# A decoder layer on one core: K by V of a head pair as one product, and feed forward's opening moved into cross attention's last three steps

## What was changed

K by V is formed for two heads at once, 128 weight columns by 130 moving columns, instead of one 64x65 product for each head; the two off-diagonal quarters are left unread, and DVE copies the diagonal ones from their new places. In cross attention the unrolled tail begins one step earlier. The turns of the last block's Q and K, feed forward's turns of x, the turns of its first weights and the groups of feed forward's steps 0 and 1 are ordered anew among the last three cross attention steps, on PE, ACT and DVE; three of the K turns go through another PSUM bank, the loads of the first packed weights begin four K turns earlier, and step 1 behind the tail falls away, being in it.

```diff
         def k_by_v(n, p):
             pe.wait_ge(kv_copied, done(n))
             pe.wait_ge(kvm_placed, done(n - 1))
-            for h in range(HG):
-                mm = pe.matmul(kvm_ps[HD * (h % 2):HD * (h % 2 + 1), h // 2 * AUG:(h // 2 + 1) * AUG],
-                               k_rows[p][:, h * HD:(h + 1) * HD], v_rows[p][:, h, :], start=True, stop=True)
+            for j in range(PAIRS):
+                mm = pe.matmul(kvm_ps[:, j * 2 * AUG:(j + 1) * 2 * AUG], k_rows[p][:, j * P:(j + 1) * P],
+                               v_rows[p][:, 2 * j:2 * j + 2, :].rearrange("p h e -> p (h e)"), start=True, stop=True)
             mm.then_inc(kvm_done, 1)
...
-                                      kvm_ps[at, 0:PAIRS * AUG].rearrange("p (j e) -> p j e", j=PAIRS))
+                                      kvm_ps[at, 0:PAIRS * 2 * AUG].rearrange("p (j e) -> p j e", j=PAIRS)
+                                      [:, :, AUG * e:AUG * (e + 1)])
...
-        LAST = range(2 + 2 * LOOPS, NB - 1)
+        LAST = range(2 + 2 * LOOPS, NB - 2)
...
     def tensor_tail(self, pe, ffn):
         b = self.NB - 1
+        a, z = b - 1, b - 2
+        self.logits(pe, a, 0, 3)
+        self.logits_t(pe, z, 1, 2)
+        self.weigh_values(pe, z, 1, 1)
+        self.turn_last_q(pe, 0)
+        self.turn_last_k(pe, 0)
+        ffn.turn_scales(pe)
...
+        ffn.turn_x(pe, 0)
+        self.logits(pe, b, 1, 1)
+        self.weigh_values(pe, z, 1, 3)
+        self.turn_last_q(pe, 2)
...
+        self.project_out(pe, a, (2, 3))
+        ffn.group(pe, 0, 4)
+        self.turn_out(pe, b, 0)
+        ffn.turn_down(pe, 1)
+        ffn.group(pe, 0, 5)
...
+        ffn.start_step(pe, 1)
+        ffn.group(pe, 1, 0)
+        ffn.group(pe, 1, 1)
         self.turn_out(pe, b, 1)
-        ffn.group(pe, 0, 4)
-        ffn.turn_down(pe, 1)
+        ffn.turn_gate_up(pe, 2)
+        for q in range(2, 5):
+            ffn.group(pe, 1, q)
         self.turn_attn(pe, b, False)
+        ffn.turn_down(pe, 2)
         for q in range(5, 8):
-            ffn.group(pe, 0, q)
+            ffn.group(pe, 1, q)
         self.project_out(pe, b, range(4))
...
-        self.early = done(4 * x.shape[1] - 1)
+        self.early = done(4 * x.shape[1] - 5)
...
         def _(pe):
-            self.tensor_step(pe, 1)
             pe.wait_ge(self.attention.measured, NB)
             for n in range(2, STEPS):
                 self.tensor_step(pe, n)
```

More of the change, by code:

```diff
@@ L819, in turn_k, with turn_last_q, turn_last_k, turn_slots @@
         self.turn_slots(pe, self.slots["k"][p], j).then_inc(self.k_turned, 1)
-    def turn_slots(self, pe, slots, j):
+    def turn_last_q(self, pe, j):
+        m = self.NB - 1
+        pe.wait_ge(self.q_lo, done(m))
+        if j == 0:
+            pe.wait_ge(self.k_cols_done, done(4 * m - 1))
+        elif j == 1:
+            pe.wait_ge(self.max_copied, done(m - 1))
+        else:
+            pe.wait_ge(self.q_cols_done, done(4 * m + j - 1))
+        self.turn_slots(pe, self.slots["q"][m % 2], j).then_inc(self.q_turned, 1)
+    def turn_last_k(self, pe, j):
+        m = self.NB - 1
+        pe.wait_ge(self.k_lo, done(m))
+        if j == 0:
+            pe.wait_ge(self.q_copied, done(m))
+            pe.wait_ge(self.added, done(m - 3))
+        elif j < 3:
+            pe.wait_ge(self.k_cols_done, done(4 * m + j - 1))
+        else:
+            pe.wait_ge(self.q_cols_done, done(4 * m + j))
+        self.turn_slots(pe, self.slots["k"][m % 2], j, self.ps_x if j < 3 else self.ps_s).then_inc(self.k_turned, 1)
+    def turn_slots(self, pe, slots, j, bank=None):
+        bank = self.ps_s if bank is None else bank
         for i in range(4):
             t = 4 * j + i
-            mm = pe.transpose(self.ps_s[:, i * P:(i + 1) * P].bitcast(F32R),
+            mm = pe.transpose(bank[:, i * P:(i + 1) * P].bitcast(F32R),
                               slots[:, 2 * t:2 * t + 2, :].rearrange("p h s -> p (h s)"), self.ident_r[:, :])
@@ L845, in turn_max @@
         pe.wait_ge(self.max_lo, done(m))
-        pe.wait_ge(self.k_cols_done, done(4 * m + 4 if turn else 4 * m + 3))
+        if isinstance(m, int) and m == self.NB - 2:
+            pe.wait_ge(self.q_cols_done, done(4 * m + 4))
+        else:
+            pe.wait_ge(self.k_cols_done, done(4 * m + 4 if turn else 4 * m + 3))
         pe.transpose(self.ps_s[:, 0:P].bitcast(F32R), self.max_turn[:, :], self.ident_r[:, :]).then_inc(self.max_turned, 1)
@@ L1015, in copy_k_cols @@
     def copy_k_cols(self, act, m, p, j):
+        bank = self.ps_x if isinstance(m, int) and m == self.NB - 1 and j < 3 else self.ps_s
         act.wait_ge(self.k_turned, done(4 * m + j))
         act.wait_ge(self.logits_t_done, done(4 * m - 8 + j))
-        act.activation(self.k_cols[p][:, 4 * j:4 * j + 4, :], self.ps_s[:, :].rearrange("p (i t) -> p i t", i=4),
+        act.activation(self.k_cols[p][:, 4 * j:4 * j + 4, :], bank[:, :].rearrange("p (i t) -> p i t", i=4),
                        ACT.Copy).then_inc(self.k_cols_done, 1)
@@ L1339, in _ @@
                     place_max(i * 2 + p, p)
-            for m in range(NB - 4, NB - 1):
+            for m in range(NB - 4, NB - 2):
                 place_max(m, m % 2)
             self.after.first_loads(sp)
-            place_max(NB - 1, 1)
+            for m in range(NB - 2, NB):
+                place_max(m, m % 2)
         @block.gpsimd
@@ L1434, in tensor_tail @@
         b = self.NB - 1
-        self.logits(pe, b, 1, 3)
[L1436 to L1441, removed]
-        self.turn_max(pe, b, False)
[L1443 to L1446, removed]
-        self.logits_t(pe, b, 1, 0)
@@ new lines, in tensor_tail @@
+        self.weigh_values(pe, z, 1, 1)
+        self.turn_last_q(pe, 0)
+        self.turn_last_k(pe, 0)
+        ffn.turn_scales(pe)
+        self.turn_out(pe, z, 0)
+        self.logits_t(pe, z, 1, 3)
+        self.logits(pe, b, 1, 0)
+        self.weigh_values(pe, z, 1, 2)
+        self.turn_max(pe, a, True)
+        self.turn_last_q(pe, 1)
+        self.turn_last_k(pe, 1)
+        ffn.turn_x(pe, 0)
+        self.logits(pe, b, 1, 1)
+        self.weigh_values(pe, z, 1, 3)
+        self.turn_last_q(pe, 2)
@@ new lines, in tensor_tail @@
+        pe.wait_ge(ffn.ln.lo_done, 1)
+        self.project_v(pe, b, 1, 0, False)
+        self.turn_last_k(pe, 2)
+        self.project_v(pe, b, 1, 1, False)
+        self.turn_out(pe, z, 1)
+        self.logits_t(pe, a, 0, 0)
+        self.logits(pe, b, 1, 2)
+        pe.wait_ge(self.k_cols_done, done(4 * b + 2))
+        self.turn_attn(pe, z, False)
+        self.turn_last_q(pe, 3)
+        self.logits_t(pe, a, 0, 1)
+        self.weigh_values(pe, a, 0, 0)
+        self.project_out(pe, z, (0,))
@@ new lines, in tensor_tail @@
+        self.turn_last_k(pe, 3)
+        self.project_out(pe, z, (1,))
+        ffn.turn_x(pe, 1)
+        self.project_out(pe, z, (2, 3))
+        self.logits(pe, b, 1, 3)
+        self.logits_t(pe, a, 0, 2)
+        self.weigh_values(pe, a, 0, 1)
+        ffn.turn_x(pe, 2)
+        self.turn_out(pe, a, 0)
+        self.logits_t(pe, a, 0, 3)
+        self.weigh_values(pe, a, 0, 2)
+        self.turn_max(pe, b, False)
+        ffn.turn_x(pe, 3)
+        self.weigh_values(pe, a, 0, 3)
+        ffn.turn_gate_up(pe, 0)
@@ L1460, in tensor_tail @@
+        self.turn_out(pe, a, 1)
+        ffn.turn_down(pe, 0)
+        self.logits_t(pe, b, 1, 0)
         ffn.start_step(pe, 0)
@@ L1462, in tensor_tail @@
         ffn.group(pe, 0, 1)
-        self.weigh_values(pe, b, 1, 2)
-        self.logits_t(pe, b, 1, 3)
-        self.weigh_values(pe, b, 1, 3)
+        self.turn_attn(pe, a, False)
         ffn.turn_gate_up(pe, 1)
+        self.logits_t(pe, b, 1, 1)
+        self.weigh_values(pe, b, 1, 0)
         ffn.group(pe, 0, 2)
         ffn.group(pe, 0, 3)
+        self.project_out(pe, a, (0, 1))
+        self.logits_t(pe, b, 1, 2)
+        self.weigh_values(pe, b, 1, 1)
+        self.project_out(pe, a, (2, 3))
[3 more added lines that the diff above has]
+        ffn.group(pe, 0, 5)
+        self.logits_t(pe, b, 1, 3)
+        self.weigh_values(pe, b, 1, 2)
+        ffn.group(pe, 0, 6)
+        ffn.group(pe, 0, 7)
+        self.weigh_values(pe, b, 1, 3)
+        ffn.start_step(pe, 1)
+        ffn.group(pe, 1, 0)
+        ffn.group(pe, 1, 1)
         self.turn_out(pe, b, 1)
-        ffn.group(pe, 0, 4)
-        ffn.turn_down(pe, 1)
+        ffn.turn_gate_up(pe, 2)
+        for q in range(2, 5):
+            ffn.group(pe, 1, q)
         self.turn_attn(pe, b, False)
+        ffn.turn_down(pe, 2)
         for q in range(5, 8):
-            ffn.group(pe, 0, q)
+            ffn.group(pe, 1, q)
         self.project_out(pe, b, range(4))
@@ L1478, in scalar_tail @@
         b = self.NB - 1
-        self.exponential(act, b - 1, 2)
-        self.copy_out(act, b - 1, 0)
-        ffn.copy_scales(act)
-        self.exponential(act, b - 1, 3)
+        a, z = b - 1, b - 2
+        self.exponential(act, z, 2)
+        self.copy_out(act, z, 0)
```

(138 more changed lines are left out.)

## The computation

```python
x = x + linear_attention(layernorm(x))     # q,k = relu(h@Wq), relu(h@Wk); kv = k^T v per head
                                           # out = (q @ kv) / clip(q . sum(k), 1e-6), then @ Wo + bo
x = x + cross_attention(layernorm(x), ctx) # rotary q and k, softmax(q k^T / 4) v, then @ Wout + bout
x = x + feed_forward(layernorm(x))         # y = (silu(gate) * up) @ w_down^T ; y / rms(y)
```

## Baseline

| what | value |
|---|---|
| median of 3 runs | 1603.66 us (1602.37 to 1606.92) |
| profiled execution, its own time | 1602.77 us |
| its span | 1600.9 us, 26734 instructions |
| PE busy | 1538.6 us (96%), 9822 matmul records |
| PEld / DVE / ACT / POOL busy | 1220.8 / 818.7 / 595.0 / 464.6 us |
| mean granted PE clock | 0.984 |
| chain that ended last | PE 90%, DVE 3%, ACT 3%, issue 2%, POOL 1% |

### One profiled run, no edit

How to read it: one execution, slowest core, us unless ns; L and a number is a source line. 1 busy time by engine, 2 the same in 40 slices (tenths; PEclk the granted TensorE clock), 3 DMA queues, 4 the chain that set the end, 5 groups by cost and what they waited for, 6 DMA issues and landing times.

```text
span 1600.9 us, 26734 instructions
## 1 busy us (share of the span) xinstructions
PE 1538.6 (96%) x9822; PEld 1220.8 (76%) x9822; DVE 818.7 (51%) x1778; ACT 595.0 (37%) x1143; POOL 464.6 (29%) x319
## 2 busy tenths in 40 slices
PE   7999999999999999999999879999999889999997
PEld 5878877778777788777788657777777656788886
DVE  5543333333333334233334676666664598677765
ACT  4322121121112121112121246665655588544443
POOL 2532104004003030040040444444442243546443
PEclk9999999999999999999999979999999899999999
DMA  5110101001001001010000100000000000000001
GB/s 167 51 53 1 54 1 31 23 1 53 1 2 53 1 1 53 2 60 0 1 1 1 40 10 9 8 8 8 8 3 3 13 13 6 1 1 27 27 1 53
DMA packets 35299, 34.06 MB, mean 21 GB/s; under 512 B 12131, under 2 KB 27506, under 8 KB 35190
## 3 DMA queue, kind: packets, MB, share of 16 engines
q1 hardware_dynamic: 35190, 32.60, 6.4%
HBM read 27.87 MB, written 4.19 MB: 20 GB/s over the span
## 4 chain that ended last, share of the span: by engine, by line
PE 90%; DVE 3%; ACT 3%; issue 2%; POOL 1%; DMA 0%; SPq 0%; DVEq 0%; POOLq 0%; ACTq 0%
PE c_ps_g L1897 8%; PE a_kv_ps L50 7%; PE a_kv_ps L51 7%; PE a_kv_ps L52 7%; PE c_ps_y L1913 6%; PE a_num_ps L413 5%; PE a_q_ps L50 4%; PE a_q_ps L51 4%; PE a_q_ps L52 4%; PE a_last_ps L51 4%; PE a_last_ps L50 4%; PE a_last_ps L52 4%; PE b_ps_s L824 3%; PE a_kvm_ps L404 3%; PE b_ps_o L867 2%; PE b_ps_x L50 2%
## 5 line engine op out<-in xcount | busy, mean ns | idle before, releaser
L534 DVE COPY a_kv_diag<-a_kvm_ps 64x130 f32<-64x130 f32 x256 | 74.4, 291 | 473.8 <-PE a_kvm_ps L404 472.0
L1975 DVE SCALAR_TENSOR_TENSOR c_acc<-c_ps_g,c_gu_s,c_acc 128x512 f32<-128x512 f32 x264 | 191.7, 749 | 64.8 <-ACT c_acc L1949 34.0
L313 ACT ACTIVATE a_k_rows<-a_kv_ps 128x256 f32<-128x256 f32 x128 | 49.0, 383 | 400.6 <-PE a_kv_ps L52 400.6
L556 DVE TENSOR_TENSOR x<-x,a_last_ps 128x512 f32<-128x512 f32 x128 | 88.0, 687 | 54.5 <-PE a_last_ps L52 54.4
L276 POOL TENSOR_TENSOR a_odd<-raw,ones 128x1024 fp32r<-128x1024 f32 (+1 forms) x12 | 29.2, 2463 | 277.0 <-PE a_last_ps L52 277.0
L328 ACT ACTIVATE a_q_cols<-a_q_ps 128x512 f32<-128x512 f32 x64 | 38.1, 597 | 178.7 <-PE a_q_ps L52 178.7
L50 PE MATMUL a_kv_ps<-even,a_h_colsh 128*128 128x512 f32 x256 | 103.0, 402 | 0.0
L51 PE MATMUL a_kv_ps<-even,a_h_colsh 128*128 128x512 f32 x256 | 101.4, 396 | 0.0
L52 PE MATMUL a_kv_ps<-even,a_h_colsl 128*128 128x512 f32 x256 | 101.4, 396 | 0.0
L51 PE MATMUL a_kv_ps<-a_odd,a_h_colsh 128*128 128x512 f32 x256 | 99.8, 390 | 0.0
L52 PE MATMUL a_kv_ps<-a_odd,a_h_colsl 128*128 128x512 f32 x256 | 99.8, 390 | 0.0
(11 more groups left out here) (378 smaller groups left out, 3954.3 us busy)
## 6 DMA issues: line engine op xcount, KB each, us to landing
raw<-in_L_attn_Wk SPq DMA_DIRECT2D x8, 512.0 KB, 4.8
raw<-in_L_attn_Wv SPq DMA_DIRECT2D x8, 512.0 KB, 6.3
raw<-in_L_attn_Wq SPq DMA_DIRECT2D x8, 512.0 KB, 3.8
raw<-in_L_attn_Wo SPq DMA_DIRECT2D x8, 512.0 KB, 7.0
x<-in_x SPq DMA_DIRECT2D x3, 1024.0 KB, 11.2
out_x<-x SPq DMA_DIRECT2D x3, 1024.0 KB, 4.2
normed<-in_ctx SPq DMA_DIRECT2D x16, 128.0 KB, 2.1
raw<-in_L_xattn_Wq SPq DMA_DIRECT2D x1, 1024.0 KB, 5.5
```

The costliest lines, as they stand in the source:

```text
L534: ins = dve.tensor_copy(kv_diag[p][at, :, AUG * e:AUG * (e + 1)], kvm_ps[at, 0:PAIRS * AUG].rearrange("p (j e) -> p j e", j=PAIRS))
L556: dve.tensor_tensor(x[:, b, :], x[:, b, :], y_ps[:, :], ALU.add).then_inc(y_added, 1)
L1975: dve.scalar_tensor_tensor(acc, self.psum("group", n, q), self.gu_s[:, a, n % self.C, k:k + 1], acc, ALU.mult, ALU.add).then_inc(self.summ ...
```

## Forecast, written ahead of the run

The prediction took the PE alone to bound linear attention, through its chain of waits. From 1603.7 us it took 16 us there and 11 us at the end of cross attention, giving 1576.7 us, range 1562 to 1592.

## Timing with the edit

Run time went down by 1.6%.

| what | before | after |
|---|---|---|
| median | 1604.08 us (1602.37 to 1606.92) | 1582.02 us (1578.46 to 1583.93) |
| ratio | | 0.9843, 95% interval 0.9822 to 0.9864 |
| span of the profiled execution | 1600.9 us | 1582.1 us |
| PE busy | 1538.6 us, 9822 records | 1520.3 us, 9310 records |
| PEld busy | 1220.8 us | 1248.1 us |

The account below looks back on a forecast made before the run.

Parts of the forecast that it names:

- The first term: Linear attention: K by V and numerators take 0.90 us a step against 1.03, 128 times; 16 us less taken.
- the second: End of cross attention: independent PE work over three steps fills part of 13.2 us idle; half taken, 11 us less.
- The prediction's rival: Linear attention: late loads stay, K by V takes 0.65 us, not 0.38; about 1628 us; chance of slower 0.09.

## Afterwards

### Why the prediction was right

The prediction was 1576.7 us, made of 16 us less in linear attention and 11 us less at the end of cross attention; 1582.02 us was measured, within its range of 1562 to 1592. The first term came for the reason given; the second was a guess of half the loss seen there, and with nothing for it at all the sum, 1587.7 us, would have been in the range too.

**The main cause: the PE no longer goes from the whole array to half arrays and back, 128 times.** Before, each of a step's four K by V products used 64 of the array's 128 columns; the numerators behind them use all. With K by V alone changed the kernel took 1587.74 us against 1605.64, ratio 0.9895. The prediction said that K by V itself would grow from 0.38 to 0.45 us, that the numerators behind it would lose the 0.2 us that they stood in the chain of waits beyond their streaming, and that 0.13 us a step are left. The chain of the kernel after shows just that, 0.45 + 0.45 us, and linear attention is 16.1 us shorter between its first and last numerators. That the switch is the reason was argued from the late loads in the trace; two kernels show it. With half arrays and the pair's 130 columns the late first load (0.37 us of idle) and the long numerators (0.64 us) were back and the time was 1626.7 us; with the whole array and as many records as before (eight) no load came late and the numerators took 0.50 us. That kernel was slow as well, 1632.13 us, but for another reason: eight loads of 128 columns made K by V 0.84 us.

The sums agree as well. Half arrays in pairs stream faster: twice the columns cost them 0.60 - 0.38 = 0.22 us, so the 65 columns of before streamed in some 0.22 us, half of the 0.45 that the whole array needs. But of the 1.03 us before, 0.22 + 0.45 are streaming and 0.36 the way into half arrays and out. The change gives up 0.22 us to save 0.36. The starts of the single records bear this out. Half-array records start in pairs, 0.007 us apart; the later pairs of the kernel before follow one another by 0.059 us with 65 columns, and with 130 columns by 0.11 us, which is as far apart as single records of 130 columns on the whole array. What is longer than these distances lies at the two ends: 0.09 us before the first pair, 0.05 behind it, 0.10 before the first numerator and 0.10 behind it, 0.34 us in all, and the same with 65 and with 130 columns. The Trainium skill, page TensorEngine Tiling (Array Packing), section Tiling Modes, says that changing the tiling mode drains the engine; this trace agrees, with the 0.36 us and with a first load that waits, though no row shows the draining itself.

**The prediction's rival did not come.** It was that the late loads have nothing to do with half arrays and stay, so that K by V costs 0.27 us more a step, 1628 us. After the change the first load of K by V follows the projection's by one product's distance, 0.23 us, with no idle before it.

**The term of the tail was mis-sized: "I take half, 11 us".** The tail is the end of cross attention with feed forward's opening woven in. From the last turn (transpose) of x to the end the traces show 398.7 us before, and 398.7 with K by V alone changed; after the change it is 392.9 us, 5.8 less, and in three more traces with the changed tail (in one of them a decoding is moved) 392.6 to 393.0. The runs of the kernel with the tail changed alone say 6.7 to 13.5 us less (ratio 0.9937), which would hold the 11. More PE work spread over three steps was to fill idle time. Over this whole stretch the PE's idle time fell only from 31.2 to 28.7 us, the rest is 3.3 us less busy time, and the clock still fell. From 20 to 100 us behind that turn the PE of the changed kernel idles 14.3 us (80 less its 18.17 + 13.43 + 19.31 + 14.79 us); before, the same stretch had 16.3 (80 less 16.89 + 17.47 + 15.13 + 14.20). Most of the idle time moved, to waits that DVE and ACT end: in the timeline of the kernel after (start, us, what, idle before it and what ended it),

```profile
1236.42 0.62 PE L1932 MATMUL c_ps_g<-c_ident_b,raw 128*128 128x128 bf16 x8 [2.43 <-DVE even L2020]
1245.28 1.01 PE L1932 MATMUL c_ps_g<-c_ident_b,raw 128*128 128x128 bf16 x8 [2.61 <-ACT raw L1914]
1274.68 1.22 PE L2028 MATMUL c_ps_g<-even,c_w_gu 128*128 128x512 f32 x2 [5.07 <-DVE stats L1229]
```

the PE waits for a block's low half, for a cast of decoded weights, and, right behind the tail, for the last block's statistics. Behind the first of them the PE runs at half the clock (busy time by windows of the kernel after, PEclk is the third column from the end):

```profile
1230.00:1240.00 10.00, 6.32 (x74) 4.75 (x75) 5.39 (x16) 7.42 (x13) 0.00 (x0) 0.90 0.15 24
1240.00:1250.00 10.00, 7.39 (x44) 5.51 (x45) 1.85 (x3) 7.58 (x12) 0.00 (x0) 0.50 0.01 2
```

In ten us the PE was busy for 6.32, and in the next ten the granted clock is 0.50, the lower level (1.2 GHz). One kernel with the same tail, and another K by V far ahead of it, kept its clock at 1.00 from 20 to 80 us behind the turn in its one execution, where the kernel after had 1.00, 0.72 and 0.93 in 20 us each; its three large waits were the same (2.4, 2.6 and 5.1 us), and it took 388.6 us from the last turn of x to the end, 10.1 less than before, near the predicted 11. The four executions with 392.6 to 393.0 us had 0.71 to 0.73 in the second of these, and the kernel with step 1 put back behind the tail lies between, 390.0 us at 0.91. Between 388.6 and 392.9 us the PE's idle time is no less (29.9 and 28.7 us), but its busy time is (358.7 and 364.2 us). So about 4 of the 5 missing us went to the slow clock in these executions; that the clock alone parts them is argued from equal code and these waits, and was not forced by a run of its own.

What the weaving of feed forward's step 1 into the tail was to bring is less than these runs can tell (some 4 us): with step 1 put back behind the tail the kernel took 1581.89 us. And the wait of 5.07 us is no loss by itself: with one decoding of weights on DVE moved out of its way it fell to 1.9 us, waits of 1.8 and 1.7 us came up for decoded weights, and the time was 1584.18 us. DVE is 17.66 of 20 us busy from 1289 us on: what the PE does earlier here, it waits for later, until DVE has decoded the weights.

**Two us in a stretch that was not changed.** From the first to the last turn of x, where both kernels issue the same work in the same order, the kernel after took 312.1 us, before 310.2. Behind its first 100 us the PE is all but fully busy at a clock of 1.00 in both, so the 2 us come from its opening, whose first 71 us had a granted clock of 0.83 before and 0.81 after. Over all the kernels run this stretch took 308.6 us at 0.88, and 312.9 and 313.2 us at 0.78; but two took 310 us and one 311.9 at the same 0.83. The two executions with the old tail took 309.9 and 310.2 us, five of the six with the new one 311.6 to 313.2 and one 308.6. That one is why I take the 2 us for the chance of an execution and not for a price of the change; no run was made to settle it, and a price of some 2 us is not ruled out.

### What to carry to other kernels

Half arrays are worth their faster streaming only where enough of it stands between two switches: here 0.22 us saved per visit (one step's K by V) stood against 0.36 us for going in and out. Look for the price not at the small product but at its neighbours, in a late first weight load and in an unchanged group that takes longer than its records' distances. And before weaving more matrix work into idle time, see which engine ends the waits: DVE was nearly full right behind here (17.66 of 20 us), and PE work done earlier only waited later.

### What the runs showed of the hardware

- One visit to half arrays cost about 0.36 us in this kernel, over a sum of 1.03 us; the idle shows on the weight loads (0.36 us before the first), while the PE's own first product came only 0.09 us late.
- Two records of half-array fp32 products of 65 columns start 0.007 us apart, and the next two 0.059 us later; one record of 130 columns on the whole array takes 0.11 us.
- A load of 128 fp32 columns is not hidden behind a record of 65 columns: eight such records took 0.84 us, 0.105 each, nearly as much as records of 130 columns (0.112).
- The same tail took 388.6 or 392.9 us in executions of two kernels, at 1.00 or 0.72 granted clock in its 20 us with the most idle time; five executions of the kernel with the tail changed alone lay between 1591.88 us (mean clock 0.992) and 1599.36 us (0.984).
